# A DLRM tower on one core: late ids by DMA, evictions with features innermost, pair triangle packed in three chunks

### What is the reference?

```python
e = jnp.stack([tbl_0[ids[:, 0]], ..., tbl_25[ids[:, 25]]], axis=1)        # [512, 26, 128]
combined = jnp.concatenate([dense[:, None, :], e], axis=1)               # 27 vectors
inter = jnp.einsum('bfd,bgd->bfg', combined, combined)
iu, ju = jnp.triu_indices(27, k=1)
z = jnp.concatenate([dense, inter[:, iu, ju]], axis=1)
h = jnp.concatenate([z, dense], axis=1)                                  # [512, 607]
h = jnp.maximum(h @ W_top1 + b_top1, 0.0)                                # 512 wide
h = jnp.maximum(h @ W_top2 + b_top2, 0.0)                                # 256 wide
y = h @ W_top3
```

### Which lines change?

The ids of picking jobs 5 to 8 come from a new input, already ordered by job. One DMA each copies them to all partitions of the `off_rows` buffer, and ScalarE copies them from there to the PSUM bank where TensorE's `ids` steps put them before. ScalarE's copies to `embT` run with the features innermost and not with the samples innermost. The triangle is packed by 13 transposes of two rows each instead of seven of four (one of two), in three groups, one for each chunk of 128 columns of `pairs`; in the tail each chunk is turned once its own group is packed. The lists of steps are ordered anew.

```diff
-BIN = 96
-FOLDS = [(2, -1, 2), (3, 1, 4), (10, -1, 4), (11, 1, 4), (18, -1, 4), (19, 1, 4), (26, -1, 4)]
-NFOLDS = len(FOLDS)
+LOADED_IDS = len(EARLY) + 1
+IDS_RING = 2
+FOLDS = [
+    [((8, 0), (11, 59)), ((9, 8), (14, 70)), ((10, 17), (20, 84)), ((18, 27), (21, 104))],
+    [((3, 128), (16, 173)), ((4, 131), (19, 189)), ((6, 135), (22, 208)), ((25, 141), (26, 230))],
+    [((1, 256), (12, 303)), ((2, 257), (13, 315)), ((5, 259), (15, 328)), ((7, 264), (17, 343)), ((23, 271), (24, 360))],
+]
+FOLDED_BY = [sum(len(chunk) for chunk in FOLDS[:c + 1]) for c in range(len(FOLDS))]
+NFOLDS = FOLDED_BY[-1]
...
 PE_ORDER = """
-    ids0 idq0 ids1 idq1 ids2 idq2 dense pick0a pick0b turn0 ids3 pick1a idq3 pick1b turn1 ids4 pick2a turn2
-    pick2b ids5 pick3a turn3 pick3b turn4 pick4a gram0 pick4b gram1 turn5 gram2 ids6 gram3 turn6 pick5a cols0
-    pick5b turn7 first0 ids7 first1 turn8 first2 ids8 first3 turn9 pick6a gram4 pick6b gram5 turn10 gram6
-    pick7a gram7 turn11 pick7b second0 cols1 second1 pick8a turn12 third0 pick8b first4 turn13 first5 first6
-    gram8 first7 turn14 gram9 gram10 gram11 second2 turn15 second3 gram12 cols2 third1 gram13 first8 turn16
-    first9 first10 gram14 first11 turn17 second4 gram15 second5 third2 cols3 taildense tailfirst0 tailfirst1
+    ids0 idq0 ids1 idq1 ids2 idq2 dense pick0a pick0b turn0 ids3 idq3 pick1a turn1 pick1b ids4 pick2a pick2b
+    turn2 pick3a turn3 pick3b turn4 pick4a gram0 pick4b turn5 gram1 gram2 gram3 pick5a cols0 pick5b first0
+    turn6 first1 turn7 first2 pick6a first3 turn8 pick6b second0 turn9 second1 gram4 third0 gram5 pick7a gram6
+    turn10 gram7 pick7b turn11 pick8a cols1 pick8b first4 turn12 first5 first6 first7 turn13 second2 gram8
+    second3 gram9 third1 turn14 gram10 gram11 turn15 gram12 cols2 gram13 first8 first9 turn16 first10 first11
+    gram14 second4 turn17 second5 gram15 third2 taildense tailcols0 tailcols1 tailfirst0 tailcols2 tailfirst1
     tailfirst2 second6 second7 third3
...
 DVE_ORDER = """
-    hot0 hot1 rest0 rest1 hot2 hot3 rest2 hot4 rest3 hot5 rest4 hot6 rest5 hot7 rest6 hot8 rest7 hot9 hot10
-    hot11 rest8 weights fold0 hot12 hot13 hot14 hot15 rest9 hot16 hot17 fold1 fold2 fold3 tailfirst tailsecond
+    hot0 hot1 rest0 hot2 rest1 hot3 rest2 hot4 rest3 hot5 rest4 hot6 rest5 hot7 rest6 hot8 rest7 hot9 hot10
+    hot11 rest8 fold0 weights hot12 hot13 hot14 hot15 rest9 hot16 hot17 fold1 fold2 fold3 tailfirst tailsecond
...
+            def load_ids(j):
+                n = j - LOADED_IDS
+                if n < IDS_RING:
+                    sp.wait_ge(shared_set, HALVES * SHARED_JOBS)
+                else:
+                    sp.wait_ge(ids_copied, n - IDS_RING + 1)
+                sp.dma_start(off_rows[:, n % IDS_RING].bitcast(I32), late_ids[n:n + 1].to_broadcast([P, 2 * JOB_COLS])
+                             ).then_inc(late_ids_in[n], 16)
...
+                if x == NLOADS - 2:
+                    for j in range(LOADED_IDS, LOADED_IDS + IDS_RING):
+                        load_ids(j)
...
+            def tail_cols(c):
+                pe.wait_ge(folded, TAIL * NFOLDS + FOLDED_BY[c])
+                if c == 0:
+                    pe.wait_ge(turned_out, len(TURNS))
+                    pe.wait_ge(cols_out, TAIL)
+                if c == 1:
+                    pe.wait_ge(hot_set, HALVES * NJOBS)
+                pe.transpose(cols_bank[c][:, c * P:(c + 1) * P], pairs[:, c * P:(c + 1) * P], ident[:]).then_inc(cols_done, 1)
...
-                nc.scalar.copy(embT[:, t * P:(t + 1) * P, f0:f1].rearrange("p b f -> p f b"),
-                               turn_ps[:, 0:(f1 - f0) * P].rearrange("p (f b) -> p f b", f=f1 - f0)
+                nc.scalar.copy(embT[:, t * P:(t + 1) * P, f0:f1],
+                               turn_ps[:, 0:(f1 - f0) * P].rearrange("p (f b) -> p b f", f=f1 - f0)
...
+            def copy_ids(j):
+                act.wait_ge(late_ids_in[j - LOADED_IDS], 16)
+                act.wait_ge(hot_set, HALVES * (j - 1))
+                nc.scalar.copy(ids_ps[j % 2][:], off_rows[:, (j - LOADED_IDS) % IDS_RING].bitcast(I32)).then_inc(ids_copied, 1)
...
-                    last = nc.scalar.copy(embT[:, c0:c0 + JOB_COLS, f0:f0 + count].rearrange("p b f -> p f b"),
-                                          src.rearrange("p (f b) -> p f b", f=count))
+                    last = nc.scalar.copy(embT[:, c0:c0 + JOB_COLS, f0:f0 + count],
+                                          src.rearrange("p (f b) -> p b f", f=count))
...
-                for g0, step, bins, at, slope in fold_places():
-                    dst = bass.AP(pairs[:].tensor, at, [[KROWS, P], [slope, bins], [1, SLOTS]])
-                    first = g0 - 1 if step > 0 else g0 - bins
-                    rows = dots[:, first:first + bins] if step > 0 else dots[:, first:first + bins][:, ::-1]
+                for (g0, at0), (g1, at1) in itertools.chain(*FOLDS):
+                    dst = bass.AP(pairs[:].tensor, at0, [[PAIR_COLS, P], [at1 - at0, 2], [1, SLOTS]])
+                    rows = dots[:, g0 - 1:g1:g1 - g0]
                     if folds_made >= 1:
                         dve.wait_ge(folded, folds_made)
                     nc.vector.transpose(dst, rows).then_inc(folded, 1)
```

More of the change, by code:

```diff
@@ L1 @@
+import itertools
 from contextlib import ExitStack
@@ L96 @@
 PAIRS = FEATS * (FEATS - 1) // 2
-BIN = 96
-FOLDS = [(2, -1, 2), (3, 1, 4), (10, -1, 4), (11, 1, 4), (18, -1, 4), (19, 1, 4), (26, -1, 4)]
-NFOLDS = len(FOLDS)
+FOLDS = [
[3 rows of a table added]
+]
+FOLDED_BY = [sum(len(chunk) for chunk in FOLDS[:c + 1]) for c in range(len(FOLDS))]
+NFOLDS = FOLDED_BY[-1]
 KC = 3
 KROWS = KC * P
+PAIR_COLS = KROWS + SLOTS // 4
 WEIGHTS_AFTER = 8
@@ L106 @@
 N2 = H2 // P
[L109 to L114, removed]
 def pair_slots():
     slots = [None] * KROWS
-    for g0, step, bins, at, slope in fold_places():
-        for k in range(bins):
-            g = g0 + step * k
+    for rows in itertools.chain(*FOLDS):
+        for g, at in rows:
             for f in range(g):
-                assert slots[at + slope * k + f] is None
+                assert slots[at + f] is None
                 i, j = sorted(0 if place == 0 else AT[place - 1] + 1 for place in (f, g))
-                slots[at + slope * k + f] = i * (FEATS - 1) - i * (i - 1) // 2 + j - i - 1
+                slots[at + f] = i * (FEATS - 1) - i * (i - 1) // 2 + j - i - 1
     return slots
 PE_ORDER = """
-    ids0 idq0 ids1 idq1 ids2 idq2 dense pick0a pick0b turn0 ids3 pick1a idq3 pick1b turn1 ids4 pick2a turn2
-    pick2b ids5 pick3a turn3 pick3b turn4 pick4a gram0 pick4b gram1 turn5 gram2 ids6 gram3 turn6 pick5a cols0
-    pick5b turn7 first0 ids7 first1 turn8 first2 ids8 first3 turn9 pick6a gram4 pick6b gram5 turn10 gram6
-    pick7a gram7 turn11 pick7b second0 cols1 second1 pick8a turn12 third0 pick8b first4 turn13 first5 first6
-    gram8 first7 turn14 gram9 gram10 gram11 second2 turn15 second3 gram12 cols2 third1 gram13 first8 turn16
-    first9 first10 gram14 first11 turn17 second4 gram15 second5 third2 cols3 taildense tailfirst0 tailfirst1
+    ids0 idq0 ids1 idq1 ids2 idq2 dense pick0a pick0b turn0 ids3 idq3 pick1a turn1 pick1b ids4 pick2a pick2b
[4 more added lines that the diff above has]
+    gram14 second4 turn17 second5 gram15 third2 taildense tailcols0 tailcols1 tailfirst0 tailcols2 tailfirst1
     tailfirst2 second6 second7 third3
@@ L140 @@
 ACT_ORDER = """
[L141 to L145, removed]
+    ahot0 split0 ahot1 split1 ahot2 dense ahot3 split2 turn0 ahot4 split3 ahot5 pick0 split4 pick1 ahot6
+    split5 ahot7 turn1 split6 pick2 turn2 ids5 split7 turn3 pick3 turn4 ids6 split8 split9 turn5 ids7 pick4
+    cols0 pick5 turn6 first0 ids8 turn7 first1 turn8 pick6 second0 turn9 second1 third0 turn10 pick7 turn11
+    cols1 pick8 turn12 first2 first3 turn13 second2 second3 third1 turn14 turn15 cols2 first4 turn16 first5
+    second4 turn17 second5 third2 cols3 first6 second6 third3
 """.split()
 DVE_ORDER = """
-    hot0 hot1 rest0 rest1 hot2 hot3 rest2 hot4 rest3 hot5 rest4 hot6 rest5 hot7 rest6 hot8 rest7 hot9 hot10
-    hot11 rest8 weights fold0 hot12 hot13 hot14 hot15 rest9 hot16 hot17 fold1 fold2 fold3 tailfirst tailsecond
+    hot0 hot1 rest0 hot2 rest1 hot3 rest2 hot4 rest3 hot5 rest4 hot6 rest5 hot7 rest6 hot8 rest7 hot9 hot10
+    hot11 rest8 fold0 weights hot12 hot13 hot14 hot15 rest9 hot16 hot17 fold1 fold2 fold3 tailfirst tailsecond
 """.split()
@@ L158, in run, with dlrm_program @@
                     *(["ab".index(number[-1])] if number[-1:] in ("a", "b") and number else []))
-def dlrm_program(nc, dense, ids_rows, ids_cols, tables, tail_rows, w1, w2, small, out):
+def dlrm_program(nc, dense, ids_rows, ids_cols, late_ids, tables, tail_rows, w1, w2, small, out):
     with ExitStack() as ctx:
@@ L190, in dlrm_program @@
         one_hot = sb("one_hot", [P, HOT_RING, HALF, 2 * JOB_COLS], F32R)
-        pairs = sb("pairs", [P, KROWS], F32)
+        pairs = sb("pairs", [P, PAIR_COLS], F32)
```

(25 more changed lines are left out.)

### Where does the old version spend its time?

The page is one execution under the profiler, slowest core; times in us unless marked ns, Lnnn a source line. Parts: engine busy times, 40 slices in busy tenths (PEclk is TensorE's granted clock), DMA queues, the critical chain, the costliest instruction groups (busy, mean ns, idle before and its releaser), DMA issues.

```text
span 110.4 us, 3688 instructions
## 1 busy us (share of the span) xinstructions
PE 92.7 (84%) x1630; PEld 87.7 (79%) x1630; DVE 66.0 (60%) x113; ACT 59.1 (54%) x89; POOL 69.9 (63%) x74
## 2 busy tenths in 40 slices
PE   0608999971999998599999989999993999996981
PEld 0608998861998996499999879999982989996980
DVE  4499999995999999599997977000000600025030
ACT  3499999929977619713940805636340052253030
POOL 2777777787777778677778777777777774000000
PEclk9999999998599999999999999999998599999999
DMA  2994877666765985223621222112211222000000
GB/s 35 258 252 95 263 200 217 174 147 192 218 194 122 302 278 177 87 53 117 183 59 33 68 55 55 48 48 64 61 53 48 48 77 53 6 0 0 6 0 1
DMA packets 5976, 12.00 MB, mean 109 GB/s; under 512 B 1948, under 2 KB 2972, under 8 KB 5960
## 3 DMA queue, kind: packets, MB, share of 16 engines
q1 hardware_dynamic: 3784, 7.30, 23.3%
q0 software_dynamic: 2176, 4.46, 15.5%
HBM read 11.75 MB, written 0.00 MB: 106 GB/s over the span
## 4 chain that ended last, share of the span: by engine, by line
PE 62%; ACT 14%; issue 8%; DVE 8%; DMA 4%; SPq 0%; ACTq 0%
PE gram_ps L417 11%; PE pick_ps L390 10%; PE pick_ps L395 9%; PE mlp_ps L438 7%; PE mlp_ps L482 7%; PE turn_ps L338 6%; DMA table<-tbl 4%; ACT table_hi L515 4%; ACT off_rows L526 3%; PE mlp_ps L434 3%; DVE table_lo L620 3%; DVE one_hot L614 2%; ACT one_hot L531 2%; DVE pairs L643 2%; PE ids_ps L351 2%
## 5 line engine op out<-in xcount | busy, mean ns | idle before, releaser
L319 POOL DMA_INDIRECT emb<-tbl,row_ids x52 | 54.2, 1042 | 17.0 <-issue 15.5
L614 DVE TENSOR_SCALAR one_hot<-ids_ps,chunk_rows 125x512 fp32r<-125x512 f32 x64 | 43.0, 743 | 2.3 <-PE ids_ps L351 1.6
L643 DVE STREAM_TRANSPOSE pairs<-gram_ps 128x128 f32<-128x128 f32 (+1 forms) x28 | 8.6, 308 | 30.8 <-PE gram_ps L417 30.0
L390 PE MATMUL pick_ps<-one_hot,table_hi 125*128 125x256 f32 x112 | 20.5, 309 | 1.3 <-issue 1.3
L507 ACT COPY embT<-turn_ps 128x512 f32<-128x512 f32 (+1 forms) x14 | 15.9, 1133 | 7.8 <-PE turn_ps L338 7.6
L395 PE MATMUL pick_ps<-one_hot,table_lo 125*128 125x256 f32 x112 | 18.9, 293 | 0.4 <-DVE table_lo L620 0.4
L390 PEld LDWEIGHTS pick_ps<-one_hot,table_hi 125*128 125x128 f32 x112 | 16.9, 210 | 1.6 <-issue 1.4
L319 POOL DMA_INDIRECT emb<-tail_rows,tail_ids x16 | 15.1, 944 | 4.9 <-issue 4.9
L395 PEld LDWEIGHTS pick_ps<-one_hot,table_lo 125*128 125x128 f32 x112 | 16.4, 203 | 0.6 <-DVE table_lo L620 0.6
L417 PE MATMUL gram_ps<-embT 128*26 128x26 f32 x1024 | 13.1, 191 | 2.7 <-issue 2.5
L417 PEld LDWEIGHTS gram_ps<-embT 128*26 128x26 f32 x1024 | 10.7, 103 | 5.4 <-issue 3.7
(11 more groups left out here) (63 smaller groups left out, 86.5 us busy)
## 6 DMA issues: line engine op xcount, KB each, us to landing
table<-tbl SPq DMA_DIRECT2D x10, 448.0 KB
w_sb<-w SPq DMA_DIRECT2D x7, 256.0 KB, 4.8
emb<-tbl,row_ids POOLq DMA_INDIRECT x52, 3.1
table<-tbl SPq DMA_DIRECT2D x10, 52.0 KB
dense_sb<-dense SPq DMA_DIRECT2D x1, 256.0 KB, 5.7
emb<-tail_rows,tail_ids POOLq DMA_INDIRECT x16
row_ids<-ids_rows SPq DMA_DIRECT2D x1, 55.0 KB, 1.8
col_ids<-ids_cols SPq DMA_DIRECT2D x1, 20.0 KB
```

The source lines that it names most:

```text
L319: pool.indirect_dma_start(emb[:, x % EMB_RING, f - f0], None, rows, bass.IndirectOffsetOnAxis(ap=ids, axis=0)).then_inc(rows_in[x], 16)
L390: pe.matmul(pick_bank[j][:, at], table_hi[0:PR, SLOT[x], half * HALF + c], hot[:, c], start=(half == 0 and c == 0), stop=False)
L614: last = nc.vector.tensor_scalar(one_hot[0:PR, k % HOT_RING, c], ids_ps[j % 2][0:PR], chunk_rows[0:PR, at:at + 1], None, ALU.is_equal)
L643: nc.vector.transpose(dst, rows).then_inc(folded, 1)
```

### What were the times without the change?

| | before |
|---|---|
| median of three runs | 114.04 us |
| the profiled execution's own time | 112.16 us |
| its span in the profile | 110.4 us |
| TensorE matmul / weight load busy | 92.7 us (84%) / 87.7 us (79%) |
| VectorE / ScalarE / GpSimd busy | 66.0 / 59.1 / 69.9 us |
| the chain that ended last, by engine | PE 62%, ACT 14%, issue 8%, DVE 8%, DMA 4% |
| granted clock of TensorE, by tens of us | 1.00, 1.00, 0.84, 0.99, 1.00, 1.00, 1.00, 1.00, 0.83, 1.00, 1.00 |
| gather, from issue to landing (median) | 3.1 us |

### Faster or slower?

Run time went up by 10.7%.

The kernel after the change takes 125.63 us (median of 12 runs, 123.89 to 126.95) against 114.23 us of the kernel before (median of 12 runs, 112.16 to 115.57). The ratio is 1.107, with a 95% interval from 1.098 to 1.116: slower by a tenth. Ratios with an interval are taken over the faster executions of each kernel, so they differ a little from the quotient of the two medians (1.100 here).

What follows compares the result with a forecast made beforehand. TensorE was taken as nearly always busy from about 30 to 98 us, ScalarE and VectorE carrying the waits before, with the gathers' pace as second limit. 114.0 - 1.1 (ahead of turn17) - 0.7 (tail) = 112.2 us, range 109.8 to 114.4.

Steps and rivals of the forecast that it cites:

- net ahead of turn17: 1.1 us gained: Everything before the last turn of gathered rows: 1.5 us from evictions plus 1.1 from id matmuls less 1.5 for folds.
- The four id copies: ScalarE, replacing four pairs of id matmuls: about 0.6 us each, on an engine idle half the time there.
- The longer folds: Before gram12: 13 narrow transposes take 3.8 us against 2.4 for seven; with only turn15 as cover, 1.5 us lost.
- the sentence on the other side: Before gram12 and cols0: longer folds stall TensorE, its clock falls to half, time stays at 115.5 us; slower had chance 0.12.
- The id matmuls that leave TensorE: TensorE, ahead of turn17: four pairs of id matmuls go, 0.23 to 0.43 us a pair, about 1.1 us saved.
- The evictions: ScalarE's copies into embT: 1200 ns towards 604; three on the chain in the first 30 us save 1.2 to 1.8 us.
- The gathers' pace as a cap: GpSimd's 68 gathers, 1.25 us apart: turn17 can't start much before 95.0 us, so at most about 1.5 us reach the end.
- The tail: After the last gram: chunks run under the other folds, last layer-1 matmul 5.8 us later instead of 6.5, 0.7 us saved.
- The chances: Whole kernel: 0.42 for faster by over 2%, 0.46 for within 2%, 0.12 for slower.

### Why was the prediction wrong?

**The main cause.** The loss lies in the new order of the engines' lists of steps and not in the new ways of computing. With the id DMAs, the id copies, the evictions with features innermost and the 13 transposes kept, the three lists of the kernel before put back and the id copies set late in ScalarE's, the kernel took 113.36 us against 112.43 of the kernel before (a ratio of the medians of 1.008, from four runs of 111.74 to 117.63). With the new lists it took 125.63 against 114.23 (1.100 by the medians, 1.107 over the faster executions).

**Forecast: 112.2 us, 1.8 us less. Measured: 11.4 us more.** What failed is the step "net ahead of turn17: 1.1 us gained" (turn17 is the last turn of gathered rows, shortly before the tail's folds). In the profiled executions turn17 came 14.0 us later instead (110.53 us against 96.52). Two of the step's terms had the wrong price, and the rest of the lists was left out.

- **The four id copies "take about 0.6 us each on ScalarE, which is idle half the time there".** The size was right (0.62 us); the price, which the sum put at nothing, was wrong. I took a share of busy time, an average, for freedom to wait. The first copy stands in ScalarE's list ahead of the split of table 7, and the DMA whose data it copies is issued at 33.07 us behind a table load and lands 3.96 us later. ScalarE stood for 4.86 us, and with it the split, VectorE's low halves and TensorE's picks (4.23 us idle, then matmuls at the lower clock, 1.22 us for four instead of 0.72). With this copy alone moved behind the split and the next turn, the ratio fell from 1.107 to 1.076 (1.064 to 1.087), about 3.5 us; the split then waited only 1.23 us, for its own table. The profile before and the diff held all of this: the DMA's place in SyncE's list, the copy's in ScalarE's, and that nobody reads these ids before the one-hot matrices of job 5, which VectorE began some 5 us after the copy. The Trainium skill, in "PSUM — Partial Sum Buffer", section "Engine vs sequencer instructions", says that the queues of ScalarE, VectorE and GpSimd are strict FIFO; the trace agrees, with 4.86 us in which the split of a table whose load was issued at 27.60 us stood behind a copy that waited.
- **The longer folds "1.5 us lost" before gram12** (the tail's first product, which waits for the folds of the tile before). A tile's folds take 3.67 us, as forecast (3.8). But 1.5 us is about what the new folds take more than the old (3.8 less 2.4), and with the cover gone TensorE waits for the old part too: with only turn15 left to run meanwhile the wait was 3.30 us, and it was followed by 9.4 us at a mean granted clock of 0.55. I had the clock's fall in the sentence on the other side, with 115.5 us, and gave it too little. With the second- and third-layer steps alone put back behind gram11, the ratio went to 1.077 (1.065 to 1.089), a gain of 3.4 us, but only 2.0 by the medians; the granted clock of the 15 us from fold2 on went from 0.66 to 0.89. How the gain divides between wait and clock stays open. With seven transposes instead of thirteen and the new lists, the ratio was 1.085 (1.075 to 1.096), so the number of transposes is worth 2.2%. Under the old lists gram12 waited 0.53 us for the 13 transposes. On the clock, the Trainium skill, "TensorE: Matmul & The Clock Gate", section "HAM oscillation — how this bites in real kernels", tells of a kernel whose waits between bursts of matmuls throttle what follows; the trace agrees, 3.30 us of waiting and then 0.55.
- **The lists were read only where they touched my sum.** I went through them at gram12 and cols0 (tile 0's `cols`). With the first id copy moved and the cover of gram12 put back in one kernel the time was 119.36 us, and with all lists of before 113.36. These 6 us, more than either place cost, are not traced to single entries; `cols` waiting about 1.1 us for tile 0's folds is one.
- **The id matmuls that leave TensorE, "about 1.1 us".** TensorE's work on ids did shrink, from 5.1 to 3.2 us busy. Under the old lists, with the evictions and all else of the change in, the time was 1.008 of the kernel before, where the evictions alone gave 0.990, so no run shows this gain at the end.

**The evictions: right in size.** They fell from 1200 to 662 ns (turns, runs of four features) and 1214 to 785 ns (picks, runs of two). Alone in the kernel before they gave 0.990 (0.983 to 0.996), about 1.2 us against the forecast 1.2 to 1.8 of the first 30 us, although ScalarE's busy time fell by 8.6. That the path was the forecast one isn't shown: the profiled execution was 2.7 us ahead at 28 us and lost it by 38 us, waiting for table 7 and at a granted clock of 0.55.

**The gathers' pace as a cap: never at work at turn17.** The forecast let turn17 start no earlier than 95.0 us. With the evictions alone it started at 96.73 us (96.52 before), but the last gather was issued at 89.63, 2.1 us earlier than before, and TensorE came to turn17 without an idle moment in front: its own work set the time, and the cap moves with the gathers. The one late wait for gathered rows stands at another place: with all of the change but the lists of before, turn14 waited 0.62 us for them (80.78 us), when that kernel was ahead of the kernel before. In the kernel after turn17 came at 110.53, 18 us behind the last gather.

**The tail: right in size, for a reason that was half of it.** From fold3's start (the tail's folds) to the last layer-1 work the prediction had 5.8 us instead of 6.5, because chunks run under the other folds, and 5.8 it was; the store moved from 9.49 to 8.78 us behind fold3's start. But with the chunks under the old lists it was 6.9 us (the store at 9.82), and with seven transposes and no chunks under the new lists 6.2. The chunks pay only since the new order takes a second-layer step out of the way, and that step is some 0.3 of the 0.7 us.

**The chances.** 0.12 for slower was too little for a change that orders the steps of three engines anew, of which I had costed two places.

### What carries over to other kernels?

Before a step that waits for a DMA is put into an engine's list, find what stands behind it there and when the DMA is issued, and put the step as late as its first reader allows; a half-idle engine is no licence to block it. When work is moved ahead of a wait that it used to cover, the wait comes back whole, and TensorE may pay for it a second time in its clock. If a change has both new mechanisms and a new order, run the mechanisms under the old order first. A limit that was worked out from one trace has to be looked for in the next: is there idle time in front of the step that it is said to hold?

### What did the runs show of the hardware?

- A ScalarE copy of 128x512 from PSUM into `embT` (27 features side by side for each sample) takes 1200 ns when neighbouring writes are 27 numbers apart, 785 ns with runs of two, 662 with runs of four and 604 with runs of sixteen. The copies with longer runs also read PSUM in another order, and no run parts the two. Most of the gain is there with runs of two. The Trainium skill, "SBUF — State Buffer", section "Door 1: The DMA port swizzle", states that SBUF has lines of 16 bytes and that each access to a new line pays. Runs of four fp32 are 16 bytes long, though with 27 numbers for each sample most of them lie across two lines; the trace agrees in that there is little left to gain behind them.
- VectorE's transpose of 128x64 takes 250 ns and of 128x128 takes 318: half the elements cost nearly four fifths, so 13 narrow ones are 3.67 us against 2.36 for seven.
- TensorE stands for 1 to 2.3 us amid grams or second-layer matmuls in these kernels (1.69 us in the kernel before, 1.01 and 1.08 in the one after, 1.79 with only the id copy moved, 2.29 with both places mended) without a wait that the profile shows. What they are stays open. Behind the 1.69 us the granted clock was 0.50 for 3 us; with the old lists and all else of the change in, 1.01 and 1.48 us were followed by no fall (1.00 throughout).
